# Router product split, one POOL wait removed and PE fillers moved in a 4-layer GNN/FFN kernel

## The chip, the cores and the metric

One Trainium2 chip, one of its cores. The time is the device time of one launch in microseconds (us), the lower the better. TensorE (PE) has a clock that is granted at one of two levels, 1.2 or 2.4 GHz; profiles show it as 0.5 or 1.0. VectorE is DVE, ScalarE is ACT, GpSimd is POOL, SyncE is SP.

## What is computed

128 nodes with 768 features go through four layers, each a graph part and a feed-forward part, each added to `x` after a layer norm:

```
x = x + GAT(ln(x))          # L0: 8 heads, softmax over edges, second GAT layer
x = x + MoE+Green(ln(x))    # L0 ffn: 8 experts, top 2, and a Green's function by a scan
x = x + GCN(ln(x))          # L1
x = x + MoE(ln(x))          # L1 ffn: 4 groups x 8 experts
x = x + GCN_adapter(ln(x))  # L2
x = x + BitLinear(ln(x))    # L2 ffn
x = x + GCN2(ln(x))         # L3
x = x + attention+router+MLP(ln(x))   # L3 ffn
```

All of it is fp32 but for the graph matrices and the quantised part. In the last part a router sees `e = gelu(r_in(...))` (512 features per node) beside the mean of `e` over nodes 1 to 127, as 1024 features, and computes `gelu(r_o1 [e, mean] + b)`. The mean is the same for all nodes.

## The kernel before

The program is written out by hand, one instruction list per engine, with semaphores between them; each engine runs its list in order. Everything of the 128 nodes lies in one tile of 128 partitions. Weights come through a ring of 8 slots of 128 x 4608 fp32 (`ring`), loaded by SP in a fixed order as slots come free.

Around the change:

- *Layer norm.* DVE writes `x` from PSUM (add_residual), takes statistics, writes `var`. POOL computes the reciprocal root of it (inverse_root, L367) into `rstd` and releases DVE, which writes `xn` in two halves (normalise, L691). PE transposes or aggregates `xn` as halves arrive (L1301, L1310), ACT and DVE copy the result to `xT`, and the products follow (product, L1342).
- *residual_bias* (L405) is a 128 x 768 addition on POOL, `xb = x + bias`, for the residual at the end of the graph part. Three calls, for layers 1, 2 and 3, each right behind the inverse_root of that layer norm in POOL's list. Each waits for `x` and also for both halves of `xn`.
- *stay_warm(n, bank)* (L1286) puts n bf16 matmuls of 512 columns, whose results are not used, into PE's list. L1521 has one of them between the second product of the first feed-forward part and the transposition L1524 of `comb`. Before the router there are 20, then the transpositions of the last layer norm (L1319), then 6.
- *The router.* product_T (L1669) computes transposed products: for each 128-wide output, it accumulates over the chunks of 128 inputs a matmul of a 128 x 128 weight block and a moving operand of 128 columns. All of its matmuls are recorded at L1680. The order on PE: `r_in` (4 outputs x 6 chunks), `wq` (6 x 6), `r_o1` (4 x 8), `wk` (6 x 6), `r_o2` (2 x 4). For `r_o1` chunks 0 to 3 are `e` and chunks 4 to 7 are the mean, broadcast over 128 columns. ACT applies Gelu with the bias to each output; `emptied` makes the third output wait until the first one's bank has been read.

Of the kernel before, what the change touches and what calls it, by code (L numbers as in the profile page):

```python
# [99 lines left out]
def build(nc, a, out):  # L100

    ctx = ExitStack()
    with ctx:
# [58 lines left out]
        def bank(n, w=WIN, off=0, rows_=P):  # L162
            return ps[0:rows_, n * WIN + off:n * WIN + off + w]
# [96 lines left out]

        def wait(eng, name, value):

            if value >= 1:
                eng.wait_ge(s(name), value)

        used = {name: 0 for name in ("dve_step", "pool_step", "act_step")}
# [19 lines left out]
        @block.sync  # L286
        def _(sp):
            def load_avec(h):

                wait(sp, "alpha_ready", h)  # L290
                sp.dma_start(avec[:], a["gat_a"][bass.ds(h, 1), :].broadcast_to([P, 2 * D])).then_inc(S["avec_in"], 16)

            def load_w1(h, par):

                if h >= 2:
                    sp.wait_ge(S["hprod"], h - 1)
                sp.dma_start(ring[:, par, :], a["gat_w1"][bass.ds(h, 1)].rearrange("o p n -> (o p) n")) \
                    .then_inc(S[f"w1_in{par}"], 16)

            def load_w2(h, par):  # L300

                if h >= 2:
                    sp.wait_ge(S["w2_used"], h - 1)
                sp.dma_start(ring[:, 2 + par, :], a["gat_w2"][bass.ds(h, 1)].rearrange("o p n -> (o p) n")) \
                    .then_inc(S[f"w2_in{par}"], 16)

            def load_step(h, par):
                load_w1(h + 1, 1 - par)
                load_avec(h)
                load_w2(h - 1, 1 - par)  # L310

            def load_unit(u):
                slot = landed[u][0]
                for name, c0, parts, n in UNITS[u]:
                    sp.dma_start(ring[0:parts, slot, c0:c0 + n], a[name]).then_inc(S[f"slot{slot}_in"], 16)

            sp.dma_start(x[:], a["x"]).then_inc(S["x_in"], 16)

            w1_0 = a["gat_w1"][0:1].rearrange("o p n -> (o p) n")
            for c in range(C):  # L320
                sp.dma_start(ring[:, 0, c * D:(c + 1) * D], w1_0[:, c * D:(c + 1) * D]).then_inc(S[first_chunk(c)], 16)
            load_avec(0)
            load_w1(1, 1)
            for h in range(1, 7):
                load_step(h, h % 2)
            load_avec(7)
            load_w2(6, 0)
            load_w2(7, 1)
            load_avec(8)

            sp.wait_ge(s("edges_summed"), 1)
            for u in range(len(UNITS)):
                if u == 4:
                    sp.wait_ge(S["hprod"], 7)
                if u == 5:
                    sp.wait_ge(S["hprod"], 8)
                if u == 6:
                    sp.wait_ge(S["w2_used"], 7)  # L340
                if u == 7:
                    sp.wait_ge(S["hprod"], 9)
                if u >= SLOTS:
                    sp.wait_ge(s(released[u - SLOTS][0]), released[u - SLOTS][1])
                if u - SLOTS == U_L2:
                    sp.wait_ge(s("w_quantised"), 1)
                load_unit(u)
            for n, (lo, hi) in enumerate(HALVES):
                sp.wait_ge(s("result_ready"), n + 1)
                sp.dma_start(out[:, lo:hi], xb[:, lo:hi]).then_inc(S["out_done"], 16)  # L350
            sp.wait_ge(S["out_done"], 32)
# [5 lines left out]
        def _(pool):  # L357
# [47 lines left out]
            def residual_bias(k, bias):  # L405

                pool.wait_ge(s("residual"), k)
                pool.wait_ge(s("xn_ready"), 2 * k + 2 if k < 6 else 2 * k)
                pool.tensor_tensor(xb[:], x[:], bias, ALU.add).then_inc(s("xb_ready"), 1)

            def load_row(dst, name, n=D):
# [78 lines left out]
        def _(act):  # L490
# [23 lines left out]
            def head_rows(h, par):  # L514

                wait(act, "hprod", h + 1)
                if h >= 2:
                    wait(act, "agg_ready", h - 1)
                    wait(act, "alpha_ready", h - 1)
                copy(h1[:, par * D:(par + 1) * D], head_psum(par)).then_inc(S["h_rows"], 1)  # L520
# [110 lines left out]
            for f in range(4):  # L631
                act.wait_ge(s("rin_ps"), f + 1)
                nc.scalar.activation(h1[:, f * P:(f + 1) * P], bank(f % 2, P), ACT.Gelu, bias=col("r_in_b", f)) \
                    .then_inc(s("eT_ready"), 1)
            for f in range(4):
                act.wait_ge(s("ro1_ps"), f + 1)
                nc.scalar.activation(h1[:, 512 + f * P:512 + (f + 1) * P], bank(6 + f % 2, P), ACT.Gelu,
                                     bias=col("r_o1_b", f)).then_inc(s("h1T_ready"), 1)
            for f in range(2):
                act.wait_ge(s("ro2_ps"), f + 1)  # L640
                nc.scalar.activation(h1[:, 1024 + f * P:1024 + (f + 1) * P], bank(f % 2, P), ACT.Gelu,
# [27 lines left out]
        def _(dve):  # L669
# [77 lines left out]
            def head_softmax(h, par):  # L747

                wait(dve, "score_row_ps", h + 1)
                wait(dve, "attn_ready", h)  # L750
                if h >= 1:
                    wait(dve, "attnT_ps", h)

                nc.vector.scalar_tensor_tensor(out=att[:, 0, :], in0=bank(7, P, 256), scalar=alpha[:, par, 1:2],
                                               in1=absent[:], op0=ALU.add, op1=ALU.add).then_inc(S["score_sum"], 1)
                wait(dve, "score_sum", h + 1)
                link(nc.vector.scalar_tensor_tensor(out=att[:, 1, :], in0=att[:, 0, :], scalar=LEAK, in1=att[:, 0, :],
                                                    op0=ALU.mult, op1=ALU.max))
                nc.vector.tensor_reduce(soft[:, 1:2], att[:, 1, :], AX.X, ALU.max, negate=True).then_inc(S["negmax"], 1)
                wait(dve, "exped", h + 1)  # L760
                link(nc.vector.tensor_tensor_reduce(att[:, 1, :], att[:, 0, :], count[:], 1.0, SEG_EPS, ALU.mult, ALU.add,
                                                    soft[:, 2:3]))
                link(nc.vector.reciprocal(soft[:, 3:4], soft[:, 2:3]))
                nc.vector.tensor_scalar(att[:, 1, :], att[:, 1, :], soft[:, 3:4], None, ALU.mult) \
                    .then_inc(S["attn_ready"], 1)

            def head_z(h):

                wait(dve, "agg_ready", h + 1)
                wait(dve, "elu_ready", h)  # L770
                b1 = cols[:, C * h:C * h + C]
                nc.vector.tensor_tensor(g1[:].rearrange("p (c n) -> p c n", n=P),
                                        ps[:, 6 * WIN:6 * WIN + D].rearrange("p (c n) -> p c n", n=P),
                                        b1.unsqueeze(2).broadcast_to([P, C, P]), ALU.add).then_inc(S["z_ready"], 1)
                wait(dve, "z_ready", h + 1)
                nc.vector.tensor_scalar(g2[:], g1[:], 0.0, None, ALU.min).then_inc(S["z_neg"], 1)

            def head_elu(h, par):

                wait(dve, "z_exp", h + 1)  # L780
                if h >= 2:
                    wait(dve, "w2_used", h - 1)
                nc.vector.scalar_tensor_tensor(out=h2[:, par * D:(par + 1) * D], in0=g2[:], scalar=-1.0, in1=g1[:],
                                               op0=ALU.add, op1=ALU.max).then_inc(S["elu_ready"], 1)
# [426 lines left out]
            nc.vector.tensor_scalar(gmean, gmean, 1.0 / (P - 1), None, ALU.mult).then_inc(s("gmean_ready"), 1)  # L1211
            dve.wait_ge(s("q_ps"), 1)
            biased_T(g2[:], 2 * WIN, col("bq")).then_inc(s("q_ready"), 1)
            dve.wait_ge(s("k_ps"), 1)
            biased_T(g3[:], 4 * WIN, col("bk")).then_inc(s("k_ready"), 1)

# [66 lines left out]
        def _(pe):  # L1283
# [63 lines left out]
            def head_product(n, par, in_value, after_first=None, halfway=None):  # L1347

                pe.wait_ge(S[f"w1_in{par}"], in_value)
                if n >= 2:  # L1350
                    pe.wait_ge(S["h_rows"], n - 1)
                w = ring[:, par, :].rearrange("p (c n) -> p c n", c=C)
                at = 0 if par == 0 else WIN + 256
# [164 lines left out]
                    if c == 0:  # L1518
                        shift_green(5 if lo == 0 else 6)
            last.then_inc(s("l0_weights_used"), 1)  # L1520
            stay_warm(1, 0)  # L1521

            pe.wait_ge(s("comb_ready"), 1)
            tr(bank(7, P, 0, 11), comb[:, 0:11], ident).then_inc(s("combT_ps"), 1)  # L1524
# [156 lines left out]
                    if emptied is not None or o == outs - 1:  # L1681
                        last_.then_inc(s(signal), 1)

            stay_warm(20)
            transpose_hats(g1, "zhat_ready", "zhatT_ps")
            stay_warm(6, 3)
            wait_unit(pe, U_RIN)
            pe.wait_ge(s("xrT_ready"), 2)
            product_T(unit(U_RIN, "r_in", "p (c n) -> p c n", c=C), 0, 4, lambda c: xT[:, c, :], "rin_ps", emptied="eT_ready")
# [2 lines left out]
            product_T(unit(U_Q, "wq", "p (c n) -> p c n", c=C), 2, C, lambda c: g1[:, c * P:(c + 1) * P], "q_ps")  # L1692
            wait_unit(pe, U_RO1)
            pe.wait_ge(s("gmean_ready"), 1)
            gmean = cell("router_mean", 4)

            def node_or_mean(c):

                return h1[:, c * P:(c + 1) * P] if c < 4 else gmean[:, c - 4:c - 3].broadcast_to([P, P])

            product_T(unit(U_RO1, "r_o1", "p (c n) -> p c n", c=8), 6, 4, node_or_mean, "ro1_ps", emptied="h1T_ready")
            wait_unit(pe, U_K)
            product_T(unit(U_K, "wk", "p (c n) -> p c n", c=C), 4, C, lambda c: g1[:, c * P:(c + 1) * P], "k_ps")
            pe.wait_ge(s("h1T_ready"), 4)
# [141 lines left out]
```

## Time and profile before

| | us |
|---|---|
| median of 3 runs | 382.01 (381.12 to 382.42) |
| profiled execution | 381.12 |
| its span | 379.3 |
| PE busy | 351.9 (93%) |
| DVE busy | 180.2 (48%) |
| POOL busy | 44.1 (12%) |
| mean granted TensorE clock | 0.977 |

The span runs from the first to the last instruction of the profiled execution. PE, PEld (its weight loads), DVE, ACT and POOL have rows of their own. An fp32 matmul leaves two records each of PE and PEld. "x12" counts records. The arrow in brackets names what ended the idle time before an instruction.

### The profile page before, as it was taken

To read this page: it belongs to the slowest core of one execution; us is meant where nothing else is said; L and a number is where in the kernel's file an instruction comes from. 1 tells how busy PE (TensorE), PEld (TensorE's weight loads), DVE (VectorE), ACT (ScalarE), POOL (GpSimd) and SP (SyncE) were. 2 spreads that over 40 slices of the span, in tenths; PEclk is the share of its full clock that TensorE was granted. 3 is DMA by queue.
4 is the path that set the end of the run, shared out by engine and by line. 5 is a ranking of instruction groups with operands and counts; after the bars stand their busy time and mean duration, and the time that the engine had idled before them with its cause. 6 is when DMAs were issued, how large, how long until landed. Compare 5 with 4: busy or idle time off the path is not lost.

```text
span 379.3 us, 4121 instructions
## 1 busy us (share of the span) xinstructions
PE 351.9 (93%) x1572; PEld 224.5 (59%) x1572; DVE 180.2 (48%) x540; ACT 59.6 (16%) x132; POOL 44.1 (12%) x71
## 2 busy tenths in 40 slices
PE   7999999899999999897899999961999999999797
PEld 3666665556565665464456555630465799976454
DVE  4926525584746654667636452346413310263411
ACT  2012110101120101021003210110011301261300
POOL 5900000020000002130120000411301100000100
PEclk9999999999999999999999999995599999999999
DMA  8999999898855171399999998934016600000001
GB/s 288 398 417 418 432 421 413 343 355 303 345 200 221 41 277 59 96 429 405 425 393 402 419 431 340 342 111 173 5 46 255 251 2 0 2 1 2 0 0 41
DMA packets 10454, 90.10 MB, mean 238 GB/s; under 512 B 2147, under 2 KB 2787, under 8 KB 6339
## 3 DMA queue, kind: packets, MB, share of 16 engines
q1 hardware_dynamic: 8238, 84.91, 56.3%
q0 software_dynamic: 800, 3.54, 2.5%
q10 hardware_dynamic: 1396, 1.40, 1.1%
q8 instruction: 12, 0.20, 0.2%
q14 instruction: 8, 0.06, 0.0%
HBM read 89.45 MB, written 0.39 MB: 237 GB/s over the span
## 4 chain that ended last, share of the span: by engine, by line
PE 84%; DVE 11%; POOL 2%; issue 2%; ACT 1%; DVEq 0%; POOLq 0%
PE ps L1398 14%; PE ps L1364 13%; PE ps L1342 10%; PE ps L1680 8%; PE ps L1290 5%; PE ps L1553 4%; PE ps L1572 4%; PE ps L1386 3%; PE ps L1427 2%; PE ps L1756 2%; PE ps L1728 2%; PE ps L1465 2%; PE ps L1310 2%; PE ps L1301 1%; DVE ring L830 1%
## 5 line engine op out<-in xcount | busy, mean ns | idle before, releaser
L1364 PE MATMUL ps<-ring,xT 128*128 128x512 f32 (+1 forms) x168 | 56.4, 486 | 0.0
L1398 PE MATMUL ps<-ring,h 128*128 128x512 f32 (+1 forms) x168 | 55.6, 486 | 0.0
L1398 PEld LDWEIGHTS ps<-ring,h 128*128 128x128 f32 x168 | 31.2, 190 | 21.9 <-issue 20.1
L1364 PEld LDWEIGHTS ps<-ring,xT 128*128 128x128 f32 x168 | 30.8, 191 | 19.5 <-issue 17.7
L1342 PE MATMUL ps<-ring,xT 128*128 128x512 f32 (+1 forms) x120 | 39.6, 487 | 0.1
L1290 PE MATMUL ps<-shiftm 128*128 128x512 bf16 x111 | 31.0, 434 | 2.1 <-POOL shiftm L385 2.1
L1342 PEld LDWEIGHTS ps<-ring,xT 128*128 128x128 f32 x120 | 22.4, 190 | 16.0 <-issue 14.7
L367 POOL TENSOR_TENSOR rstd<-var,mhalf 128x1 f32<-128x1 f32 x10 | 6.5, 645 | 170.3 <-DVE var L684 142.5
L742 DVE CUSTOM_DVE_ANT_0 g<-h,avec 128x768 f32<-128x768 f32 x9 | 8.6, 958 | 36.1 <-ACT h L492 31.0
L830 DVE TENSOR_SCALAR ring<-ring,idxb,ewb 128x128 bf16<-128x128 bf16 x99 | 22.5, 308 | 0.0
L1290 PEld LDWEIGHTS ps<-shiftm 128*128 128x128 bf16 x111 | 11.8, 109 | 18.0 <-issue 7.0
L492 ACT ACTIVATE h<-ps 128x768 f32<-128x768 f32 (+3 forms) x18 | 11.6, 656 | 59.6 <-PE ps L1364 16.2
L492 ACT ACTIVATE xT<-ps 128x256 f32<-128x256 f32 (+2 forms) x22 | 8.6, 392 | 77.5 <-PE ps L1301 39.2
L1680 PE MATMUL ps<-g,ring 128*128 128x128 f32 x144 | 16.4, 275 | 0.0
L1680 PEld LDWEIGHTS ps<-g,ring 128*128 128x128 f32 x144 | 16.2, 192 | 0.0
L1572 PE MATMUL ps<-ring,h 128*128 128x512 f32 (+1 forms) x48 | 16.2, 490 | 0.0
L1553 PE MATMUL ps<-ring,xT 128*128 128x384 f32 x48 | 16.1, 488 | 0.0
L1572 PEld LDWEIGHTS ps<-ring,h 128*128 128x128 f32 x48 | 8.9, 190 | 6.6 <-issue 6.1
L1386 PEld LDWEIGHTS ps<-attnT,h 128*128 128x128 f32 x96 | 12.0, 192 | 0.4
L1553 PEld LDWEIGHTS ps<-ring,xT 128*128 128x128 f32 x48 | 8.9, 190 | 5.6
L870 DVE TENSOR_TENSOR x<-ps,xb 128x512 f32<-128x512 f32 (+1 forms) x8 | 4.4, 553 | 16.0 <-PE ps L1342 12.7
L1386 PE MATMUL ps<-attnT,h 128*128 128x128 f32 x96 | 12.0, 275 | 0.0
(332 smaller groups left out, 446.4 us busy)
## 6 DMA issues: line engine op xcount, KB each, us to landing
ring<-in_gat_w SPq DMA_DIRECT2D x15, 2304.0 KB, 10.5
avec<-in_gat_a SPq DMA_DIRECT2D x9, 768.0 KB, 8.4
ring<-in_l_w SPq DMA_DIRECT2D x3, 2304.0 KB, 34.8
ring<-in_gat_w SPq DMA_DIRECT2D x6, 384.0 KB, 5.9
ring<-in_l_w SPq DMA_DIRECT2D x2, 1152.0 KB, 6.5
ring<-in_l1f_w1a SPq DMA_DIRECT2D x1, 2304.0 KB, 21.5
ring<-in_l1f_w1b SPq DMA_DIRECT2D x1, 2304.0 KB, 26.1
ring<-in_l1f_w2a SPq DMA_DIRECT2D x1, 2304.0 KB, 31.7
```

What stands on the lines that cost most here:

```text
L492: return nc.scalar.activation(dst, src, ACT.Copy)
L742: link(nc.vector.tensor_tensor_reduce(g3[:], hp, avec[:, 0:D], 1.0, 0.0, ALU.mult, ALU.add, alpha[:, par, 0:1]))
L830: last_ = nc.vector.tensor_scalar(oh_src[:, 1 + k, e, :], iotab, idxb[:, 1, e:e + 1], ewb[:, k, e:e + 1], ALU.is_equal, ALU.mult)
L1290: mm(bank(spare), some[:, 0:P], some[:, 0:WIN], start=True, stop=True)
L1310: last = mm(T_at(c), src[:, c * P:(c + 1) * P], adjT[:], start=True, stop=True)
L1342: last = mm(ps[:, at + lo:at + hi], xT[:, c, :], w[:, c, lo:hi], start=(c == 0 and not biased), stop=(c == C - 1))
L1364: last = mm(ps[:, at + lo:at + hi], xT[:, c, :], w[:, c, lo:hi], start=(c == 0), stop=(c == C - 1))
L1386: last = mm(ps[:, 6 * WIN + c * P:6 * WIN + (c + 1) * P], h1[:, par * D + c * P:par * D + (c + 1) * P], attnT[:, par, :], start=True, stop ...
L1398: last = mm(ps[:, 4 * WIN + lo:4 * WIN + hi], h2[:, par * D + c * P:par * D + (c + 1) * P], w[:, c, lo:hi], start=False, stop=False)
L1553: last_ = mm(bank(g, H0), xT[:, c, :], weights[:, c, lo:lo + H0], start=(c == 0), stop=(c == C - 1))
L1572: last_ = mm(ps[:, lo:hi], h2[:, g * H0 + c * P:g * H0 + (c + 1) * P], weights[:, 3 * (g % 2) + c, lo:hi], start=False, stop=(g == 3 and c ...
L1680: last_ = mm(to, weights[:, c, o * P:(o + 1) * P], operand(c), start=(c == 0), stop=(c == chunks - 1))
```

## The change

Five edits, beside tests of whether a head number is a plain integer, which it is in every call:

1. residual_bias no longer waits for `xn_ready`.
2. The fillers at L1521 go from 1 to 7.
3. The fillers before the router's transpositions go from 20 to 12, and the 6 behind them go.
4. `r_o1` is split. 16 matmuls with a moving operand of one column (the mean) give 128 x 4 values in PSUM. DVE adds the bias column to them, and the 16 matmuls on `e` follow; they write the same bank, so PE waits for DVE's addition first.
5. The Gelu of `r_o1` takes this sum as its bias; ACT waits for it once.

```diff
@@ residual_bias
                 pool.wait_ge(s("residual"), k)
-                pool.wait_ge(s("xn_ready"), 2 * k + 2 if k < 6 else 2 * k)
                 pool.tensor_tensor(xb[:], x[:], bias, ALU.add).then_inc(s("xb_ready"), 1)
@@ scalar engine
+            act.wait_ge(s("ro1_bias"), 1)
             for f in range(4):
                 act.wait_ge(s("ro1_ps"), f + 1)
                 nc.scalar.activation(h1[:, 512 + f * P:512 + (f + 1) * P], bank(6 + f % 2, P), ACT.Gelu,
-                                     bias=col("r_o1_b", f)).then_inc(s("h1T_ready"), 1)
+                                     bias=cell("ro1_bias", 4)[:, f:f + 1]).then_inc(s("h1T_ready"), 1)
@@ vector engine
             biased_T(g2[:], 2 * WIN, col("bq")).then_inc(s("q_ready"), 1)
+            dve.wait_ge(s("ro1g_ps"), 1)
+            nc.vector.tensor_tensor(cell("ro1_bias", 4), bank(6, 4), col("r_o1_b"), ALU.add).then_inc(s("ro1_bias"), 1)
@@ tensor engine
-            stay_warm(1, 0)
+            stay_warm(7, 0)
...
-            stay_warm(20)
+            stay_warm(12)
             transpose_hats(g1, "zhat_ready", "zhatT_ps")
-            stay_warm(6, 3)
...
-            gmean = cell("router_mean", 4)
-
-            def node_or_mean(c):
-
-                return h1[:, c * P:(c + 1) * P] if c < 4 else gmean[:, c - 4:c - 3].broadcast_to([P, P])
-
-            product_T(unit(U_RO1, "r_o1", "p (c n) -> p c n", c=8), 6, 4, node_or_mean, "ro1_ps", emptied="h1T_ready")
+            w = unit(U_RO1, "r_o1", "p (c n) -> p c n", c=8)
+
+            for f in range(4):
+                for c in range(4):
+                    last = mm(bank(6, 1, f), w[:, 4 + c, f * P:(f + 1) * P], cell("router_mean", 4)[:, c:c + 1],
+                              start=(c == 0), stop=(c == 3))
+            last.then_inc(s("ro1g_ps"), 1)
+            pe.wait_ge(s("ro1_bias"), 1)
+            product_T(w[:, 0:4, :], 6, 4, lambda c: h1[:, c * P:(c + 1) * P], "ro1_ps", emptied="h1T_ready")
```

## Rows read from the trace of the kernel before

**Rows 1.** The page: the chain that ended last, by engine.
```profile
PE 84%; DVE 11%; POOL 2%; issue 2%; ACT 1%; DVEq 0%; POOLq 0%
```

**Rows 2.** The chain of waits in order: start us, us, engine, tile, line.
```profile
238.53 0.49 DVE xn L691
...
267.55 5.66 PE ps L1290 x13
```

**Rows 3.** Timeline, 181.4 to 190.2: start us, us, engine, line, op, idle before.
```profile
181.86 0.38 PE L1290 MATMUL ps<-shiftm 128*128 128x512 bf16 x1
...
182.41 0.28 PE L1524 MATMUL ps<-shiftm,comb 128*11 128x128 f32 x1 [0.17 <-DVE comb L1023]
...
186.94 0.56 POOL L367 TENSOR_TENSOR rstd<-var,mhalf 128x1 f32<-128x1 f32 x1 [20.20 <-DVE var L684]
187.54 0.87 DVE L691 TENSOR_SCALAR xn<-x,mv,rstd 128x384 f32<-128x384 f32 x2 [0.68 <-POOL rstd L367]
...
188.07 1.60 PE L1310 MATMUL ps<-adj1T,xn 128*128 128x128 f32 x12 [0.98 <-DVE xn L691]
188.55 1.81 POOL L409 TENSOR_TENSOR xb<-x,row 128x768 f32<-128x768 f32 x1 [1.05 <-DVE xn L691]
```

**Rows 4.** Timelines of DVE and POOL, at 77 and 163; line L776 (ns min/median/max).
```profile
77.33 1.18 DVE L776 TENSOR_SCALAR g<-g 128x768 f32<-128x768 f32 x1
...
75.54 2.55 POOL L424 TENSOR_TENSOR xb<-x,row 128x768 f32<-128x768 f32 x1 [28.95 <-DMA bias<-in_fc_b]
...
163.16 0.66 POOL L367 TENSOR_TENSOR rstd<-var,mhalf 128x1 f32<-128x1 f32 x1 [2.94 <-DVE var L697]
163.79 1.80 POOL L448 TENSOR_TENSOR g<-g 11x768 f32<-11x768 f32 x1
...
L776 DVE TENSOR_SCALAR g<-g x8: 559/559/1175, 31.3 to 142.0; 128x768 f32<-128x768 f32 x8
```

**Rows 5.** Timeline, 290 to 304, before the router.
```profile
291.23 4.48 PE L1290 MATMUL ps<-shiftm 128*128 128x512 bf16 x20
...
293.43 0.68 DVE L1191 TENSOR_SCALAR xn<-x,mv,rstd 128x768 f32<-128x768 f32 x1 [0.69 <-POOL rstd L367]
...
295.96 0.94 PE L1319 MATMUL ps<-shiftm,g 128*128 128x128 f32 x6 [0.25 <-DVE g L1195]
...
296.72 1.05 DVE L712 TENSOR_SCALAR xT<-ps,cols 128x128 f32<-128x128 f32 x3 [0.42 <-PE ps L1319]
...
298.03 5.52 PE L1680 MATMUL ps<-xT,ring 128*128 128x128 f32 x48
```

**Rows 6.** Timelines, at 239 and 271: the other two layer norms with a residual_bias.
```profile
239.07 0.94 PE L1301 MATMUL ps<-shiftm,xn 128*128 128x128 f32 x6 [0.28 <-DVE xn L691]
...
270.80 0.87 DVE L691 TENSOR_SCALAR xn<-x,mv,rstd 128x384 f32<-128x384 f32 x2 [0.66 <-POOL rstd L367]
...
273.00 1.57 PE L1310 MATMUL ps<-adj1T,xn 128*128 128x128 f32 x12
```

**Rows 7.** Timelines: weight loads at 303 and 165; line L1712 and DVE behind it.
```profile
303.28 8.12 PEld L1680 LDWEIGHTS ps<-g,ring 128*128 128x128 f32 x72
...
164.97 0.64 PEld L1483 LDWEIGHTS ps<-gatew,xT 128*128 128x128 f32 x5
...
L1712 PE MATMUL ps<-ring,h x4: 169/252/253, 329.3 to 329.5; 128*128 128x4 f32 x4
...
329.81 0.16 DVE L1219 TENSOR_TENSOR cells<-ps,rows 128x4 f32<-128x4 f32 x1 [2.03 <-PE ps L1712]
```

**Rows 8.** Timelines of PE; stretches: length, busy by engine, PEclk, DMA, GB/s.
```profile
70.66 0.33 PE L1378 MATMUL ps<-shiftm,att 128*128 128x128 f32 x1 [1.72 <-DVE att L764]
...
254.00:256.00 2.00, 0.14 (x1) 0.00 (x0) 1.90 (x5) 0.00 (x0) 1.30 (x2) 1.00 0.62 240
256.00:258.00 2.00, 0.00 (x0) 0.00 (x0) 0.66 (x2) 0.00 (x0) 1.35 (x5) 0.52 1.03 442
...
260.19 0.80 PE L1646 MATMUL ps<-identb,h 128*128 128x128 bf16 x6 [6.05 <-DVE h L1139]
```

More of the change, by code:

```diff
@@ L261, in wait @@
         def wait(eng, name, value):
-            if value >= 1:
+            if not isinstance(value, int) or value >= 1:
                 eng.wait_ge(s(name), value)
@@ L293, in load_w1 @@
             def load_w1(h, par):
-                if h >= 2:
+                if not isinstance(h, int) or h >= 2:
                     sp.wait_ge(S["hprod"], h - 1)
@@ L300, in load_w2 @@
             def load_w2(h, par):
-                if h >= 2:
+                if not isinstance(h, int) or h >= 2:
                     sp.wait_ge(S["w2_used"], h - 1)
@@ L516, in head_rows @@
                 wait(act, "hprod", h + 1)
-                if h >= 2:
+                if not isinstance(h, int) or h >= 2:
                     wait(act, "agg_ready", h - 1)
@@ L750, in head_softmax @@
                 wait(dve, "attn_ready", h)
-                if h >= 1:
+                if not isinstance(h, int) or h >= 1:
                     wait(dve, "attnT_ps", h)
@@ L770, in head_z @@
                 wait(dve, "elu_ready", h)
-                b1 = cols[:, C * h:C * h + C]
+                if isinstance(h, int):
+                    b1 = cols[:, C * h:C * h + C]
+                else:
+                    b1 = cols[:, bass.ds(h * C, C)]
                 nc.vector.tensor_tensor(g1[:].rearrange("p (c n) -> p c n", n=P),
@@ L780, in head_elu @@
                 wait(dve, "z_exp", h + 1)
-                if h >= 2:
+                if not isinstance(h, int) or h >= 2:
                     wait(dve, "w2_used", h - 1)
@@ L1349, in head_product @@
                 pe.wait_ge(S[f"w1_in{par}"], in_value)
-                if n >= 2:
+                if not isinstance(n, int) or n >= 2:
                     pe.wait_ge(S["h_rows"], n - 1)
```

## The prediction

> **What bounds the kernel now.** I read the page first. PE is the engine to watch: it holds 84% of the chain that ended last, DVE 11%, POOL 2% [rows 1]. The mean granted clock of 0.977 shows that TensorE is at full clock but for a short stretch. So a change counts where it moves the start of PE work or lets that clock drop. I then read the chain in order of time: between the stages it leaves PE and runs DVE, POOL, DVE, back to PE. There a layer norm ends, POOL computes the reciprocal root, DVE writes `xn`, and PE's first aggregate or transposes wait for the first half of it [rows 2, 3]. Of the fillers of stay_warm, 13 before L1310 at 267.55 stand on it too [rows 2]. DMA is no party: no edit moves a load that PE waits for.
>
> The profiled execution took 381.12 us, its span 379.3, so 1.8 lie around it. The median shown is 382.01, 0.9 above. I work out a difference in the profiled execution and add it to the median.
>
> **Edits that cost nothing.** The isinstance tests: every head number is a plain integer in these loops, so the same instructions come out.
>
> **The filler at L1521, from 1 to 7.** Before, the one filler starts at 181.86 and the transposition L1524 starts at 182.41, held by DVE's `comb` for 0.17 [rows 3]. One filler at full clock takes 0.216 (20 of them span 4.48 [rows 5], one alone 0.38 [rows 3]: 4.10 over 19). Seven end at 181.86 + 1.51 = 183.37, and PE runs in order. So L1524, and with it the copy, L1528 and the next residual, come 183.37 - 182.41 = **0.96 us** later. Nothing hides it: L1524 feeds the chain directly. The ends: 0.96, and 6 x 0.216 = 1.30 if the 0.33 of slack were not there; I take 0.96.
>
> **The wait taken from residual_bias.** It held POOL's 128x768 addition (1.81 us) back until DVE had written `xn`; POOL then started at 188.55 [rows 3]. The kernel has three such places. Without it POOL's next instruction after the root is this addition. How soon? At L448, which also has satisfied waits before it, POOL's next starts 0.03 before the recorded end of the root (163.79 against 163.16 + 0.66, [rows 4]). DVE starts `xn` 0.04 after that end (187.54 against 186.94 + 0.56, [rows 3]). So POOL's addition starts first, by 0.07, at about 187.47.
>
> What then happens is in the trace once. The same addition for layer 0 started at 75.54, before DVE's L776 at 77.33. The eight L776 take 0.559 at the median, but this one took 1.18 and ended 0.42 after POOL's end (75.54 + 2.55 = 78.09; 77.33 + 1.18 = 78.51) [rows 4]. So a DVE tensor_scalar from SBUF to SBUF stands until POOL's addition is done. L691 has 384 columns instead of 768, worth 0.20 less (0.68 for L1191's 768 [rows 5] against 0.48 to 0.49 [rows 2]), so its first half ends 0.22 after POOL: 187.47 + 1.80 + 0.22 = 189.49, where it ended at 188.02. That is **1.47 us** later per place, and PE's L1310 waits for it.
>
> The Trainium skill, page SBUF — State Buffer, section "Who interferes with whom", says that a VectorE operation in a two-port mode and a GpSimd operation exclude each other for a whole instruction, and that the one that issues first wins. By it POOL first gives this sum, and DVE first would give nothing; the latter is a rival below.
>
> Of the three places, those with `xn` at 187.54 and at 238.53 pay it: PE has run out of fillers there and stands 0.98 and 0.28 for `xn` [rows 3, 6]. Two make **2.94**. The third, `xn` at 270.80, lies beside the 13 fillers at half clock: PE starts L1310 at 273.00 [rows 2, 6]. With the addition from about 270.73, the first half ends at 270.73 + 1.80 + 0.22 = 272.75 and the second 0.40 later, while PE's fourth chunk wants it only at 273.00 + 3 x 0.22. So 0 there; without that cover it would be 1.0 to 1.47. The ends per place: 0 if DVE comes first, 1.8 if a whole addition is added. POOL itself gains a microsecond for its later DMAs, which nobody is late for.
>
> **The router's first output product.** Before, 4 outputs x 8 chunks of 128 columns; after, 16 such matmuls and 16 of one column. Each fp32 matmul is two records. The pace at 128 columns: 72 weight loads in 8.12 us, (8.12 - 0.19) / 71 = 0.112 per record. At the 9 columns of L1483: 5 weight loads in 0.64, (0.64 - 0.19) / 4 = 0.112 [rows 7]. The weight load sets both, and the one-column matmuls have the same 128x128 weights. So 16 x 0.2235 = 3.57 us before and after: **0** gained. The ends: 0, and -3.57 if one column cost nothing.
> The Trainium skill, page TensorE: Matmul & The Clock Gate, section "Wait — 56ns, not 53.3ns?", gives a floor of 25 ns between small matmuls. By it 32 records would save 32 x 0.087 = 2.8 us, an estimate from that page. The row at 9 columns speaks against it.
>
> The added waits cost. PE waits for `ro1_bias` behind the last one-column matmul: DVE must see it, add 128x4 from PSUM and release PE, and everything of the product and of `wk` is queued behind. The nearest rows: the last L1712 record starts at 329.5, DVE's 128x4 addition at 329.81, and it takes 0.16 [rows 7]. With the 0.04 of a release, PE resumes 0.5 after that last start, where it would have gone on after 0.11, and it loses its prefetched weight load. That is 0.39, or 0.5 with the weight load; I take **0.45**. DVE is free: its 0.96 us bias of q starts with the 3.57 us of one-column matmuls. ACT's wait for the same bias comes earlier than its first product. With 4 chunks an output takes 0.89; a Gelu frees its bank in time, since two outputs lie between.
>
> **The fillers before the router, 20 to 12, and 6 to none.** The 20 end just before `g` is ready and L1319 waits 0.25 for DVE anyway [rows 5], so 8 fewer give 0. The 6 let the first product start at 298.03; DVE's last `xT` piece ends at 296.72 + 1.05 = 297.77 [rows 5], plus 0.05 for the release and 0.10 for a weight load no longer fetched ahead: **-0.1**. The ends: 0 and -0.4.
>
> **Sum**: 0.96 + 2.94 + 0 + 0.45 - 0.1 = **+4.25 us**. 382.01 + 4.25 = **386.3**.
>
> **What could be added: the clock.** Idle time of PE of 1.72 us left the clock at full (L1378, [rows 8]). After PE's last record ended at 254.14, it fell just after 256 (mean 0.52 from 256 to 258), and the 13 fillers from 267.55, 5.66 us of them, ran at half clock (1.2 GHz) before it was back [rows 2, 8]. The change makes new gaps: 0.98 + 1.47 = about 2.4 us before L1310, 0.28 + 1.47 = 1.75 at the second place, and 2.1 before L1319 (12 fillers end at 291.23 + 2.59 = 293.82, `g` comes at 295.96) with another 0.9 close behind. These lie between the gap that was harmless and the one that was not. A fall before L1342's wide matmuls costs half of up to 5.66, so at most 2.8. A fall at the router costs little while matmuls have 128 columns: six such passes took 0.80 at half clock, no more than 0.13 each [rows 8].
>
> **The rivals.**
> 1. *The clock falls in a new gap.* For: gaps of 2.1 and 2.4, longer than any that the trace shows at full clock. Against: in the fall seen, PE then stood for 6 us. Price 0 to 2.8, taken as 1.8: 388.1.
> 2. *DVE's `xn` gets in before POOL.* For: the margin is 0.07 us, and no row shows how long after its recorded start an operation first reads. Against: the two starts as the rows give them. Then 2.94 goes and 1.31 stays: 383.3.
> 3. *Not slower: one column is cheap.* Mechanism: the 16 one-column matmuls go at the pace of their columns, not of their weight load. At most 3.57 is saved: 382.7, which is no change. It decides from a saving of 3.1, that is when such a pair of records costs under 0.03 us instead of 0.2235. For: no row has one column in a long run. Against: the run with 9. With the page's 25 ns floor the time is 383.5.
> 4. *2 and 3 together*: 382.01 + 1.31 - 3.57 = 379.8, faster. That the smaller router product does not do what it says, namely save PE time, is not a rival but part of the forecast.
>
> **How the numbers follow.** Forecast as summed (385.3 to 387.2): 0.48. Rival 1: 0.25. Rival 2: 0.13. Rival 3: 0.06, a third of it under 383.2. Rivals 2 and 3 together: 0.03. Something unseen on either side: 0.05. Within 0.3% (1.15 us, about what this measurement can tell) reaches up to 383.16; rival 2 stands just above it, so half of it counts as the same: same 0.12, faster 0.05, slower 0.83. The range leaves out half of rivals 2 and 3 below and the worst clock falls above: 383.1 to 389.3.
>
> **What would show it.** L1524 at about 183.4 behind 7 fillers. POOL's addition right behind the root, three times, and the first L691 after it at 1.9 to 2.0 us instead of 0.48. One-column records 0.112 apart, then a PE gap of 0.4 to 0.5 released by DVE. No filler before the router and its first record 0.1 after `xT`. Wrong would make it: L691 still at 0.48 with the addition begun (rival 2), one-column records closer than 0.08 (rival 3), a granted clock of 0.5 after L1310 (rival 1).

## The result

| | before | changed |
|---|---|---|
| median, us | 381.81 (381.12 to 382.42) | **397.01** (395.05 to 398.86) |
| profiled execution, us | 381.12 | 393.60 |
| its span | 379.3 | 391.8 |
| mean granted clock of it | 0.977 | 0.952 |

The ratio is 1.0398, 95% interval 1.0337 to 1.0459: 15.2 us slower. Slower was forecast, but 386.3 with a range up to 389.3. The changed program measured on another occasion, without the isinstance tests (e15), gave 394.64, ratio 1.0271 (1.0173 to 1.0369).

The page of the changed kernel (busy share in tenths of 40 slices; PEclk is the granted clock; then the chain by engine):

```profile
span 391.8 us, 4106 instructions
...
PE 358.7 (92%) x1564; PEld 231.0 (59%) x1564; DVE 185.1 (47%) x541; ACT 59.7 (15%) x132; POOL 43.9 (11%) x71
...
PEclk9999999999999999999899999885799696999999
```

PE is busy 6.8 us longer, although it has eight fillers fewer (1564 records for 1572) and no other matmul more. The clock row shows why: below 9 it now stands near 190, near 245, from 262 to 279, and near 305 and 325, where the kernel before was low in one stretch alone, from 256 to 273. A mean clock of 0.952 over 391.8 us is 2 x 0.048 x 391.8 = 37.6 us at half clock (1.2 GHz); before it was 17.4. The difference is 20 us, worth up to 10.

**Where the 12.5 us of the profiled execution came from**, by comparing starts in the two chains. L-numbers of PE are 5 higher in the changed kernel (L1295 is the filler, L1315 the aggregate, L1685 product_T).

The late layer norm, timeline of the changed kernel (start us, us, engine, line, op, idle before):

```profile
181.49 1.67 PE L1295 MATMUL ps<-shiftm 128*128 128x512 bf16 x7
...
183.00 0.27 PE L1529 MATMUL ps<-shiftm,comb 128*11 128x128 f32 x1
...
187.52 0.56 POOL L367 TENSOR_TENSOR rstd<-var,mhalf 128x1 f32<-128x1 f32 x1 [21.14 <-DVE var L684]
188.06 1.79 POOL L408 TENSOR_TENSOR xb<-x,row 128x768 f32<-128x768 f32 x1
188.12 2.44 DVE L691 TENSOR_SCALAR xn<-x,mv,rstd 128x384 f32<-128x384 f32 x2 [0.68 <-POOL rstd L367]
...
190.13 2.66 PE L1315 MATMUL ps<-adj1T,xn 128*128 128x128 f32 x12 [2.45 <-DVE xn L691]
```

Against [rows 3]: POOL's addition stands right behind the root instead of 1.05 us later, both halves of `xn` take 2.44 instead of 0.87, and PE is idle 2.45 instead of 0.98. The same happens at the second place (idle 1.74 instead of 0.28, [rows 6]). Behind that gap the twelve records of L1315 take 2.66 instead of 1.60. The stretches show it (length, PE, PEld, DVE, ACT, POOL busy, PEclk, DMA share, GB/s):

```profile
188.00:190.50 2.50, 0.37 (x3) 0.37 (x4) 2.38 (x2) 0.00 (x0) 2.50 (x4) 0.99 1.10 465
190.50:194.10 3.60, 3.60 (x15) 2.77 (x14) 0.49 (x2) 0.77 (x2) 0.98 (x2) 0.53 0.95 403
194.10:198.00 3.90, 3.90 (x11) 1.75 (x10) 0.00 (x0) 0.00 (x0) 0.00 (x0) 1.00 0.98 337
...
245.00:248.50 3.50, 3.05 (x16) 1.85 (x14) 0.42 (x1) 0.85 (x3) 0.58 (x2) 0.51 0.90 338
...
306.50:310.00 3.50, 3.50 (x19) 3.50 (x18) 0.00 (x0) 0.61 (x2) 0.00 (x0) 0.51 0.01 5
310.00:317.00 7.00, 7.00 (x65) 7.00 (x65) 0.85 (x2) 0.86 (x3) 0.00 (x0) 1.00 0.00 0
...
320.60:324.40 3.80, 3.79 (x32) 3.70 (x31) 0.96 (x1) 0.00 (x0) 0.00 (x0) 0.89 0.00 0
324.40:331.00 6.60, 6.36 (x32) 6.36 (x33) 0.16 (x1) 1.10 (x3) 0.00 (x0) 0.55 0.00 0
```

Four new stretches at 0.5: behind each of the two gaps, at the router's first product, and from the end of the run of one-column matmuls on. From 306.5 to 310 PE counts as fully busy but passes 19 records in 3.5 us, against 65 in 7.0 at full clock.

The router, timeline of the changed kernel:

```profile
302.31 0.96 PE L1324 MATMUL ps<-shiftm,g 128*128 128x128 f32 x6 [1.99 <-DVE g L1198]
...
304.26 8.30 PE L1685 MATMUL ps<-xT,ring 128*128 128x128 f32 x48 [0.99 <-DVE xT L712]
...
320.43 3.95 PE L1703 MATMUL ps<-cells,ring 128*128 128x1 f32 x32
...
324.42 0.16 DVE L1218 TENSOR_TENSOR cells<-ps,cols 128x4 f32<-128x4 f32 x1 [2.83 <-PE ps L1703]
324.64 6.38 PEld L1685 LDWEIGHTS ps<-h,ring 128*128 128x128 f32 x32 [0.34 <-DVE cells L1218]
```

The same 48 records of `r_in` took 5.52 before [rows 5] and take 8.30 now. L1703, the 32 one-column records, runs at full clock until 323.6 and at half for its last three records. The account, each the growth of the lag between the starts of the same instruction in the two kernels:

| | forecast | in the profile |
|---|---|---|
| fillers at L1521: L1529 at 183.00, was 182.41, and the start of the program 0.35 earlier | 0.96 | 0.94 |
| `xn` held up, two places on the chain | 2.94 | 2.94 |
| one-column matmuls and the release over DVE, at full clock | 0.45 | 0.32 |
| fillers before the router (`r_in` 1.95 behind L1324, was 2.07 behind L1319) | -0.1 | -0.12 |
| clock: first norm and its product 1.66, second 1.32, `r_in` with `wq` 2.77, end of the one-column run 0.32, `r_o1` with `wk` 2.84 | at most 2.8, in 1 of 4 | **8.9** |
| given back: at the start (12 fillers in 4.74, were 5.11) 0.35, at the third norm 0.17 | | -0.52 |

The sum is 12.5, as measured. The run and the release took 4.21 (320.43 to 324.64) for 3.57. How much of that is clock is read from e11_undo_rb, where the same run kept the full clock:

```profile
313.95 3.63 PE L1704 MATMUL ps<-cells,ring 128*128 128x1 f32 x32
317.84 2.57 PE L1686 MATMUL ps<-h,ring 128*128 128x128 f32 x14 [0.26 <-DVE cells L1219]
```

There it is 3.89, so 0.32 are direct and the other 0.32 are clock.

### The profile page after: what moved, and what is told of

The parts are those of the page before. It is cut to its first block, busy times and chain, and to the rows that moved or that the text cites. A ratio compares the mean times of both kernels' runs of the same rounds, so it can differ in the third digit from the quotient of the medians.

```text
span 391.8 us, 4106 instructions
## 1 busy us (share of the span) xinstructions
PE 358.7 (92%) x1564; PEld 231.0 (59%) x1564; DVE 185.1 (47%) x541; ACT 59.7 (15%) x132; POOL 43.9 (11%) x71
## 4 chain that ended last, share of the span: by engine, by line
PE 74%; issue 12%; DVE 10%; POOL 2%; ACT 1%; DVEq 0%; POOLq 0%
PE ps L1403 14%; PE ps L1369 13%; PE ps L1347 10%; PE ps L1685 8%; PE ps L1295 4%; PE ps L1391 3%; PE ps L1762 2%; PE ps L1432 2%; PE ps L1734 2%; PE ps L1470 2%; PE ps L1315 2%; POOL rstd L367 1%; DVE ring L833 1%; DVE xn L691 1%; PE ps L1703 1%
## 5 line engine op out<-in xcount | busy, mean ns | idle before, releaser
L1295 PE MATMUL ps<-shiftm 128*128 128x512 bf16 x103 | 28.6, 432 | 2.1 <-POOL shiftm L385 2.1
L1295 PEld LDWEIGHTS ps<-shiftm 128*128 128x128 bf16 x103 | 11.0, 109 | 17.2 <-issue 6.9
L1685 PE MATMUL ps<-g,ring 128*128 128x128 f32 x144 | 16.4, 275 | 0.0
L1685 PEld LDWEIGHTS ps<-g,ring 128*128 128x128 f32 x144 | 16.2, 192 | 0.0
L1206 DVE TENSOR_TENSOR g<-ps,cols 128x768 f32<-128x768 f32 x2 | 1.9, 957 | 21.5 <-PE ps L1685 21.5
```

The source lines that it names most:

```text
L1295: mm(bank(spare), some[:, 0:P], some[:, 0:WIN], start=True, stop=True)
L1685: last_ = mm(to, weights[:, c, o * P:(o + 1) * P], operand(c), start=(c == 0), stop=(c == chunks - 1))
```

## The experiments

The ratios are against the kernel before, measured beside each; a "+" in us is what the ratio makes of its median.

**One edit at a time.** e1_rb:

```diff
-                pool.wait_ge(s("xn_ready"), 2 * k + 2 if k < 6 else 2 * k)
```


> The kernel before with only the wait on xn_ready taken out of residual_bias. Theory A (waits plus clock): POOL's addition holds the first half of xn up by 1.47 us at two places, 2.9 us, and the gaps of PE that this makes let the clock fall twice, which adds 1.7 and 1.3 us as in the profile of the changed kernel: +5.9 us, about 387.7, with granted clock 0.5 right after both gaps. Rival B (waits only; the falls of the changed kernel need its other edits): +2.9, about 384.7, the clock full at both places.

Measured: 388.46, ratio 1.0177 (1.0129 to 1.0225), so +6.8. `xn` is late as in the changed kernel. In the profile the clock is at half from 193.0 on and L1309, the aggregate behind the first gap, takes 2.93 for twelve records. Behind the second gap it stayed full, against the expectation. The lower end, +4.9, is more than the 2.9 of the wait alone: rival B falls.

e2_rfill:

```diff
-            stay_warm(20)
+            stay_warm(12)
...
-            stay_warm(6, 3)
```


> The kernel before with only the fillers before the router changed, 20 to 12 and 6 to none. Theory A: the direct effect is -0.3 us, and the clock falls at the router's first products and costs 3.0 us as in the profile of the changed kernel: +2.7, about 384.5. Rival B: the 8 and 6 fillers covered idle time only and the clock holds: -0.3, about 381.5.

Measured: 384.89, ratio 1.0078 (1.0025 to 1.0130), +3.0. The chain has the router in one piece, 3.1 us more than the 30.37 it took before, and the stretch behind the removed fillers is at half clock:

```profile
300.12 33.47 PE ps L1680 x272
...
299.50:306.30 6.80, 6.18 (x30) 6.21 (x31) 1.43 (x5) 2.08 (x6) 0.00 (x0) 0.51 0.35 139
```

So these fillers covered time in which PE had nothing to do, and were still worth some 3 us (0.9 to 5.0 by the interval).

e3_split: the split of `r_o1` with DVE's addition and the waits, as in the diff of the change.

> The kernel before with only the split of the r_o1 product (16 matmuls of one column, DVE's addition, the waits). Theory A: records of one column are 0.112 to 0.119 us apart, so nothing is saved; the release over DVE costs 0.47; the run of one-column matmuls lets the clock fall and the matmuls of r_o1 and wk behind it cost 3.0 us more: +3.5, about 385.3. Rival B (waits only): +0.5, about 382.3, clock full throughout the router.

Measured: 384.45, ratio 1.0075 (1.0051 to 1.0099), +2.9. The clock falls inside the run of one-column matmuls, at 313.5, with nine or ten of its 32 records to come and 2.2 us before DVE's addition:

```profile
311.04 4.60 PE L1702 MATMUL ps<-cells,ring 128*128 128x1 f32 x32
315.67 0.16 DVE L1216 TENSOR_TENSOR cells<-ps,cols 128x4 f32<-128x4 f32 x1 [3.47 <-PE ps L1702]
...
311.00:313.60 2.60, 2.60 (x26) 2.60 (x25) 0.96 (x1) 0.00 (x0) 0.00 (x0) 0.98 0.00 0
313.60:320.40 6.80, 6.54 (x31) 6.46 (x32) 0.16 (x1) 0.73 (x2) 0.00 (x0) 0.51 0.00 0
320.40:331.00 10.60, 10.60 (x97) 10.60 (x96) 0.96 (x1) 0.95 (x3) 0.00 (x0) 1.00 0.01 2
```

e4_f7:

```diff
-            stay_warm(1, 0)
+            stay_warm(7, 0)
```


> The kernel before with only the filler count at L1521 changed, 1 to 7. Both theories: the transposition of comb comes 0.96 us later and nothing else changes: +0.96, about 382.8. A rival with another sign: the extra fillers keep a clock up that would fall in some executions, and the time is the same or lower.

Measured: 382.46, ratio 1.0004 (0.9977 to 1.0030): no difference told, though 0.96 is inside the interval. In its profile the seven fillers stand on the chain for 1.51 us, as expected. The mean clock of its ten executions was 0.969 to 0.982, of the kernel before mostly 0.968 to 0.977, and its profile has 13.6 us at half clock for 17.1 in the kernel before; that the clock gives back some of the delay fits this and is not shown.

**Is it the gap that lets the clock fall?** e5_rb_cover: e1_rb, and at the two places

```diff
-            stay_warm(11)
+            stay_warm(18)
```


> As e1_rb (no wait on xn_ready in residual_bias), with the fillers ahead of the two late layer norms raised from 11 to 18 each, so that 7 x 0.216 = 1.5 us of the new gaps are filled. Theory A (the gap lets the clock fall): only POOL's delay stays, 2 x 1.47 = +2.9 us, about 384.9, no fall of the clock in the 10 us behind either place. Rival C (the narrow work behind the gap or POOL's addition lets it fall, not the gap): still about +6.4 as in e1_rb, 388.5.

Measured: 385.04, ratio 1.0084 (1.0049 to 1.0118), +3.2. The 0.95 left of the first gap is harmless, and the twelve records are back at 1.60:

```profile
184.32 4.06 PE L1289 MATMUL ps<-shiftm 128*128 128x512 bf16 x18
189.33 1.60 PE L1309 MATMUL ps<-adj1T,xn 128*128 128x128 f32 x12 [0.95 <-DVE xn L690]
```

At the second place the transpositions start at 241.80 behind a gap of 0.24, and the clock stays full behind them too. It falls only at 247.3 (0.86 from 240 to 250). That fall is not the gap's: in e10_warm_more and e11_undo_rb, where this norm is as in the kernel before, the clock falls as far behind it, at 5.7 us for 5.5 here. The total is what POOL's delay alone gives; the falls made about half of e1_rb's cost. Rival C falls.

**Is it the one-column matmuls, or the release over DVE?** e6_split128: e3_split, with the mean broadcast to 128 columns in the same 16 matmuls:

```diff
-                    last = mm(bank(6, 1, f), w[:, 4 + c, f * P:(f + 1) * P], cell("router_mean", 4)[:, c:c + 1],
+                    last = mm(bank(6, 128, f * 128), w[:, 4 + c, f * P:(f + 1) * P], cell("router_mean", 4)[:, c:c + 1].broadcast_to([P, 128]),
```


> As e3_split, but the 16 matmuls on the mean have it broadcast over 128 columns again, each into 128 columns of PSUM of which DVE reads one; number of matmuls, weight loads, DVE's addition and all waits as in e3_split. Theory A (the run of one-column matmuls lets the clock fall): +0.5 us, about 382.5, clock full in the router. Rival D (the release over DVE, a gap of some 0.3 us, lets it fall): +2.4 as in e3_split, 384.5.

Measured: 382.67, ratio 1.0018 (0.9980 to 1.0055), +0.7. Same gap behind DVE, and the clock holds:

```profile
311.00:315.00 4.00, 4.00 (x38) 4.00 (x37) 0.96 (x1) 0.00 (x0) 0.00 (x0) 1.00 0.02 4
315.00:322.00 7.00, 6.75 (x60) 6.55 (x60) 0.16 (x1) 1.47 (x4) 0.00 (x0) 1.00 0.00 0
```

So making the mean one column wide saves nothing and costs some 2 us through the clock. The two intervals still touch; what settles it are the profiles, with the fall of e3_split ahead of DVE's release. Rival D falls. The stretch 313.6 to 320.4 of e3_split passed 31 records where this one passes 60 in 7.0.

**Is the rest of the 15 us clock alone?** e8_after_cover: the changed kernel with 18, 18, 20 and 6 fillers and 128 columns for the mean.

> The changed kernel with its waits but with PE kept busy: 18 fillers instead of 11 before the two late layer norms, 20 and 6 before the router as in the kernel before, and the mean broadcast over 128 columns as in e6_split128. The filler count of 7 at L1521, residual_bias without its wait, the split and its waits are as changed. Theory A (the rest of the 15 us is clock alone): the direct terms of the forecast stay, 0.96 + 2.94 + 0.47 = +4.4, about 386.2. Rival E (the parts delay each other in another way, beyond the clock): 390 or more.

Measured: 388.27, ratio 1.0136 (1.0063 to 1.0208), +5.2. The forecast's direct sum of 4.3 is inside; some 10 of the 15.2 us are gone though every direct delay is still there. The profiled execution still has the fall near 250 of e5_rb_cover and one near 365, a place where profiles of other runs fall too. In all, 20.5 us are at half clock, for 17.1 before.

**POOL's order against DVE.** e9_pool_later: e1_rb, with a one-column write and a wait for it ahead of the addition.

```diff
                 pool.wait_ge(s("residual"), k)
-                pool.wait_ge(s("xn_ready"), 2 * k + 2 if k < 6 else 2 * k)
+                link(pool.memset(cell("pause"), 0.0))
```


> As e1_rb (no wait on xn_ready), but POOL writes one column of a scratch cell and waits for that ahead of each addition, so that the addition starts some 0.2 us later, after DVE's first half of xn instead of before it. Theory F (the one that starts first keeps the other out): the first half of xn takes 0.48 us again, POOL's addition is the one that is stretched, no new gap, no new fall of the clock: 0 to +0.5 us, about 382. Rival G (an addition of POOL beside DVE costs DVE the same in either order): first half still near 1.9 us, +6 as in e1_rb, 388. Between them: POOL gets in between the two halves, the second is 1.5 us late, +2 to +3.

Timeline of its first place:

```profile
187.50 0.09 POOL L408 MEMSET cells<- 128x1 f32 x1
187.57 2.59 DVE L691 TENSOR_SCALAR xn<-x,mv,rstd 128x384 f32<-128x384 f32 x2 [0.68 <-POOL rstd L367]
187.66 1.80 POOL L409 TENSOR_TENSOR xb<-x,row 128x768 f32<-128x768 f32 x1
...
189.74 1.60 PE L1310 MATMUL ps<-adj1T,xn 128*128 128x128 f32 x12 [2.61 <-DVE xn L691]
```

DVE's record starts 0.09 before that of POOL's addition, the addition takes its undisturbed 1.80, and DVE waits it out. So theories F and G are not told apart: POOL was not late enough. The pause, too, is a write by POOL, recorded 0.07 before DVE's start and ending 0.02 after it, so the run can't say whether DVE or POOL was first. Rows of the kernel before have DVE first, with other operations:

```profile
254.46 1.01 DVE L1118 SCALAR_TENSOR_TENSOR g<-x,mv,row 128x768 f32<-128x768 f32 x1
254.62 1.26 POOL L367 TENSOR_TENSOR rstd<-var,mhalf 128x1 f32<-128x1 f32 x1 [11.65 <-DVE var L1115]
```

POOL's root, 0.55 to 0.56 at the norms above, took 1.26 here and ended after DVE. That the later one pays speaks for F; for `xn` against this addition no run shows it.

The profiled execution took 384.57 at clock 0.977: with a gap of 2.61 us, longer than the 2.45 of the changed kernel, and no fall of the clock behind it. That is 2 x 1.6 us of waits and little else. The other three took 390.9 to 392.0 at 0.960 and 0.961, 13 us more at half clock; at which places they spent it no trace shows. So a gap of this length can let the clock fall, but does not in each execution, and I give no time of e9 as a verdict.

**A version that beats the kernel before.** e7_l2warm keeps PE busy in the feed-forward part of layer 2, where before it stood for 6.05 us [rows 8]:

```diff
+            stay_warm(26)
             pe.wait_ge(s("constants"), 2)
...
             last.then_inc(s("bit_ps"), 1)
+            stay_warm(18)
             pe.wait_ge(s("bits_ready"), 3)
...
-            stay_warm(13)
+            stay_warm(16)
```


> The kernel before with 26 fillers in the wait before L1646, 18 in the wait before L1655 and 16 instead of 13 before the next layer norm, all in time in which PE waits for DVE. Theory A: the clock doesn't fall in the feed-forward part of layer 2, fillers and the first products there run at full clock, and L1310 starts when xn is there, about 271.3 instead of 273.0: -1.7 us, about 380.3, mean clock 0.99. Rival: the fall there costs nothing since it is hidden by DVE, and the fillers delay the transpositions: 0 to +0.5.

Measured: **379.41**, ratio 0.9932 (0.9898 to 0.9966), 2.6 us faster. That is under 1%, but clear of no change. Its clock row is full over this stretch, and 16 fillers now take 3.63 us where 13 took 5.66 [rows 2], so L1310 waits for `xn` instead of for fillers:

```profile
PEclk9999999999999999989999999999999999999999
...
261.24 0.52 PE L1647 MATMUL ps<-identb,h 128*128 128x128 bf16 x6 [0.34 <-DVE h L1139]
...
267.73 3.63 PE L1290 MATMUL ps<-shiftm 128*128 128x512 bf16 x16
271.68 1.60 PE L1310 MATMUL ps<-adj1T,xn 128*128 128x128 f32 x12 [0.32 <-DVE xn L691]
```

e10_warm_more is e7_l2warm and adds `stay_warm(4, 1)` before L1507's wait and `stay_warm(3)` behind the fc2 product.

> As e7_l2warm, with 4 more fillers in the wait before L1507 (1.3 us of idle PE in the profile before) and 3 between the fc2 product and the transpositions behind it (0.8 us). Theory A: the falls of the clock that remain in some executions, near 175 and 365 us, go: 0 to -0.7 against e7_l2warm, about 379.0, and a narrower spread. Rival: the fillers themselves are late and cost up to 0.5: 379.9.

Measured: 380.07, ratio 0.9933 (0.9900 to 0.9966). No gain over e7_l2warm, but a narrower spread (378.7 to 380.6 against 378.6 to 381.9).

**Do the edits add up?** Each of these leaves one edit out of the changed kernel.

e11_undo_rb puts the wait on `xn_ready` back.

> The changed kernel with only the wait on xn_ready put back into residual_bias. If the parts add up, this takes away what e1_rb added, 6.4 us: about 390.6. If the 15.2 us hold 3 us that come only when the edits act together: if they go with this one, about 387.6 (what e2_rfill, e3_split and e4_f7 sum up to); if they stay, about 390.6.

Measured: 385.68, ratio 1.0113 (1.0089 to 1.0138). Taking back this one edit removes 11.3 of the 15.2 us by medians, 9.0 against e15, where alone it added 6.4.

e12_undo_split has the old `r_o1` product.

> The changed kernel with the r_o1 product of before (8 chunks of 128 columns, no wait over DVE). Edits left: residual_bias, filler counts. If edits add up: 397.0 - 2.4 = 394.6. If the further falls need the one-column run beside the two late layer norms: as the sum of e1_rb, e2_rfill and e4_f7, 391.6 or less.

Measured: 390.55, 1.0173 (1.0084 to 1.0261), from 386.6 at clock 0.978 to 398.0 at 0.940.

e13_undo_rfill has the 20 and 6 fillers.

> The changed kernel with 20 and 6 fillers before the router as before. If edits add up: 397.0 - 2.8 = 394.2. If the fall at the router's first products decides over the one behind the one-column run: as the sum of e1_rb, e3_split and e4_f7, 391.2 or less.

Measured: 394.04, 1.0274 (1.0190 to 1.0358).

e14_undo_f7 has one filler at L1521.

> The changed kernel with 1 filler at L1521 as before. If edits add up: 397.0 - 0.4 to 1.0 = 396.3. If the 0.96 us shift against the chip's own time is what lines the gaps up with the falls: 393 or less.

Measured: 388.94, 1.0176 (1.0100 to 1.0252).

e15_all_again is the changed kernel without the isinstance tests.

> The changed kernel again, without the isinstance tests. Same instructions, so 397.0 as before; granted clock 0.94 to 0.95; a second profile shows whether the four new falls stand at the same places (behind both late layer norms, at r_in, at r_o1 or wk) or elsewhere.

Measured: 394.64, from 389.7 to 397.8. Its profiled execution is at half clock in the same places as the first one; the stretch behind the second norm, not shown, runs from 246.0 to 256.2:

```profile
188.00:191.40 3.40, 0.95 (x7) 0.74 (x7) 2.44 (x2) 0.00 (x0) 3.34 (x4) 1.00 1.00 423
191.40:195.00 3.60, 3.60 (x11) 2.36 (x11) 0.42 (x1) 0.77 (x2) 0.61 (x2) 0.53 1.00 427
...
307.60:314.40 6.80, 6.09 (x29) 6.12 (x30) 1.52 (x5) 2.17 (x7) 0.00 (x0) 0.51 0.35 144
328.00:335.00 7.00, 6.75 (x33) 6.66 (x33) 0.16 (x1) 1.10 (x3) 0.00 (x0) 0.52 0.00 0
```

The four single edits sum to 6.4 + 2.8 + 2.4 + 0.4 = 12.0 by medians. The whole gave 15.2 and 12.5 in its two series. With spreads of 8 us inside one program, I can't claim that the edits make more falls together than alone, nor exclude it: e11 took away more, and e14 more, than the same edits add alone. This part stays open.

**Do the falls stand where the edits are?** Over all 17 profiles the granted clock answers this better than the times do:

| place of the fall | profiles with the gap, the removed fillers or the run | with a fall | profiles without | with a fall |
|---|---|---|---|---|
| within 1 us of the end of the first norm's gap, 2.45 to 2.61 | 7: changed, e1, e9, e12 to e15 | 4: not e9, e13, e14 | 10 | 0 |
| within 1.5 us behind the second norm's gap, 1.74 to 1.90 | 7: the same | 4: not e1, e9, e14 | 10 | 0 |
| router's first products, no fillers before them | 6: changed, e2, e11, e12, e14, e15 | 5: not e11 | 11 | 0 |
| inside the one-column run or less than 2 us behind it | 6: changed, e3, e11, e13 to e15 | 6 | 11 | 0 |

Without its gap, removed fillers or run, no profile has a fall at the place; with it most have one, and with the one-column run all. e9, e13 and e14 kept the full clock behind the first gap; in e13_undo_rfill the aggregate behind it took its 1.60:

```profile
190.27 1.60 PE L1312 MATMUL ps<-adj1T,xn 128*128 128x128 f32 x12 [2.45 <-DVE xn L691]
```

How long a fall lasts differs too: behind the one-column run 3.4 us (e11, e14) or 6.8, behind the second gap 3.4 or 10.2. Falls near 168 to 177 and 361 to 375 come and go in profiles that changed nothing there; they are part of the spread. What decides whether a gap brings a fall stays open.

The half-clock time per execution orders the results all the same. In the kernel before, executions with 17.4 or 17.5 us of it took 380.6 to 381.7, with 24.4 took 383.2 to 383.5, with 31.5 took 386.2 to 386.4. Those of the changed kernel had 37.6 to 47.7 us and took 393.6 to 398.9, in e15 24.0 to 44.4 us and 389.7 to 397.8.

## Why the prediction was wrong, point by point

- *Edits that cost nothing*: nothing in e15 without the tests contradicts it.
- *Fillers at L1521*: 0.94 for 0.96 in the profile. e4_f7 by itself came to +0.4 by medians, too small to tell from 0 or from 0.96.
- *The wait taken from residual_bias*: right in mechanism and size. The first half of `xn` took 1.96 in place of 0.48, that is 1.48 for 1.47. It ended 0.23 after POOL. That DVE stood for the whole of POOL's instruction agrees with the Trainium skill, page SBUF — State Buffer, section "Who interferes with whom". The third place was hidden: its root came 6.50 later and the aggregate behind it only 6.36.
- *Rival 2 (DVE first)* did not occur. My margin of 0.07 us between recorded starts held; how far it could shrink e9 does not show, because its pause is itself a POOL write that started before DVE.
- *One-column matmuls*: nothing saved, as forecast. At full clock the records start 0.111 us apart (31 of them from 313.99 to 317.33 in e11), for the 0.112 forecast. Rival 3 falls, and for matmuls that each load new weights the 25 ns of the Trainium skill, page TensorE: Matmul & The Clock Gate, section "Wait — 56ns, not 53.3ns?", are not reached. The section "LDWEIGHTS (loading the stationary operand)" of that page, about 107 ns for 128 columns as an estimate, is near what the trace shows at full clock; at half clock the starts lie 0.21 apart (314.85 and 315.07 in e3_split), and there the measurement decides.
- *The release over DVE*: 0.32 with the run, for 0.45. PE resumed 0.51 after the last start, as forecast (317.33 to 317.84 in e11), but the run ahead of it was 0.08 shorter.
- *Fillers before the router*: -0.12 for -0.1 directly.
- *What could be added: the clock.* This is the step that failed, in three ways. It was named, as rival 1, but left out of the sum. First, its size and chance: I priced one fall at 1.8 us, with a chance of 1 in 4, where the changed kernel has four at the same places in both of its profiles. Their price in the first was 8.9 us. Second, "a fall at the router costs little while matmuls have 128 columns". I took that from six bf16 passes of L1646, 0.80 us at half clock [rows 8], without a reading of them at full clock; e7_l2warm has it, 0.52. The fp32 ones slow down too: L1315 went from 1.60 to 2.66 for twelve records, and the router's first 120 records from 13.40 to 16.17. Third, I looked for gaps of PE only. The run of one-column matmuls is no gap, PE is shown busy throughout, and the clock fell inside it (e3), with 128 columns not (e6).

The direct terms sum to 4.1 us in the profile, for 4.25 forecast, and e8 with the clock mostly covered gave 388.3 for the 386.3 forecast. The error is in treating the clock as a mishap beside the sum instead of as a term of it.

## What to carry to other kernels

A filler that hides in a wait is not free to remove: count what PE does in the microseconds behind it. Ask of every edit on PE's path what it does to the clock, and price a fall with the pace of the very instructions that stand behind it, same type and width. Replacing wide matmuls by narrow ones with the same weight loads saves no time and can lower the clock; and before a POOL operation on large SBUF tiles is let loose, look which DVE operation starts in the same 2 us.

## What the runs showed of the hardware

- A DVE tensor_scalar of 128x384 fp32 in SBUF stood until POOL's 128x768 addition ended (2.44 us for two that take 0.87), also where DVE's record started 0.09 us earlier than the addition, behind a 0.09 us write by POOL (e9).
- fp32 matmuls of 128 columns with a weight load each: 0.112 us per record at full clock, 0.213 at half clock (16 records start from 305.46 to 308.66 in the changed kernel).
- One column instead of 128: 0.111 us per record at full clock and 0.21 at half, in effect the same. In all six profiles with a run of 32 such records the clock fell, in four inside the run (e3_split: at 313.5, 2.5 us into it) and in two (e11, e14) less than 2 us behind it; with 128 columns in the same run (e6, e8) it stayed full.
- A gap of PE of 2.45 us was followed by half clock in four profiles (changed, e1, e12, e15) and by full clock in two (e13, e14); one of 2.61 left it full (e9), as 0.95 did (e5, e8). One program differs by 7 to 11 us between executions with its time at half clock (e9, e12).
